# Gate layer and first expert's first layer in three passes of high and low parts, in a cross attention and mixture kernel on eight cores

## The chip, the cores and the metric

The kernel runs on the 8 cores of one Trainium2 chip. Every core computes 14 of the 112 query rows of all 16 batches and reads all contexts and all weights; the cores do not exchange data. The time is that of the device in microseconds (us), for the slowest core. In a profile the engines are PE (TensorE, matrix products), PEld (its weight loads), DVE (VectorE), ACT (ScalarE), POOL (GpSimd) and SP (SyncE, which here issues transfers). L12 is line 12 of the kernel.

## What is computed

The layer norm of `x` makes queries; they attend over a context of 375 rows in 16 heads; the result is added to `x`. Then a mixture follows in which the gate mixes the weights of eight experts, one gate value per position and expert, averaged over the batch:

```python
x = x + _L0_xattn_ref(_layernorm(x), ctx_1024, w_q, b_q, w_kv, b_kv, w_out, b_out)
n = _layernorm(x)                        # transposed: x[b], 256 wide
h = relu(einsum('bsh,oh->bso', n, gW1) + gb1)      # gate layer, 256 x 256
gate = einsum('bsh,eh->bse', h, gW2) + gb2
g = gate.mean(axis=1)                    # a mean over the 16 batches
W1 = einsum('be,eoi->boi', g, eW1); b1 = g @ eb1   # 8 experts, 1024 x 256
W2 = einsum('be,eoi->boi', g, eW2); b2 = g @ eb2
y = relu(einsum('bsi,boi->bso', n, W1) + b1)
x = x + einsum('bsi,boi->bso', y, W2) + b2
```

The kernel never forms the mixed weights: it multiplies the tokens by an expert's gate value and sums the experts' products on PE.

## The kernel before

**Parts.** Most products are not plain fp32. A tensor is split into a high part (a copy to the type fp32r, on ACT or DVE) and a low part (the original less the high part, on POOL or DVE), and a product is three passes: high by high, high by low, low by high. `tile_three` (L288) issues these three matmuls for one tile; `two` (L298, L301) issues them as two, the first of which takes both parts of the right side at once.

**Attention.** Step s of the loops of all engines (s from 2 to 16) works on several batches at once. PE computes the scores of batch s (L1130, 12 matmuls), transposes the probabilities of batch s-1 (`probs_transpose`, L1171, 6) and weighs the context of batch s-2 (`weigh_context`, through `two`; the last batch, 15, through `three` at L288, with 18 matmuls). ACT makes the high part of the context rows (`context_rows_high`, L569), the exponentials (L581) and the high part of the transposed probabilities (L588). DVE takes the maxima (`row_max`, L806), makes the high part of the transposed context (`context_high`, L802), the low part of the probabilities (`probs_low`, L811, which both the next transposes and the weighing wait for) and sums (`sums_out`, L819). POOL makes the low parts of the context: `context_low` (L513) and `context_rows_low` (L518); `weigh_context(b)` waits for the latter. On every engine the order is that of the code.

**Between attention and experts.** The sums of the exponentials are inverted on DVE (`recip_wide` L904, `recip_parts` L912: both read two operands from SBUF) and spread by PE (L1313). PE makes the heads' outputs (L1300) and the output product (L1325), with the row mean as a further column. DVE adds the residual, which gives `x_cent` (L923).

**The gate.** PE transposes `x_cent` (L1122), ACT copies it to `xt_first` (`tokens_copy`, L573), and the two plain fp32 products that the change touches read it: `gate_hidden` (L1335: 2 halves of the tokens x 2 tiles, 256 columns) and `first_expert` (L1345: 8 blocks of 128 hidden rows x 2 tiles, 224 columns). One plain fp32 matmul stands as two records in the trace: 8 and 32 records. Meanwhile DVE computes the layer norm's inverse root in a chain of small steps (L745 statistics, L751 aggregation, L756 to L783), and applies it behind the gate product (`h_gate`, L940). PE issues blocks 0 to 3 of the first expert, waits for ACT's relu of `h_gate` (`gh_done`), sums over the batches (L1362), spreads the root (L1208), issues block 4, spreads the gate (L1370, `rep_mm`), and issues blocks 5 to 7. DVE then makes `gate_rep`, the gated tokens (L967) and their low parts (L974); the low parts of the gated tokens of experts 2 to 4 are made by POOL (L551).

**Experts.** 30 chunks of weights of 512 KB go through four slots: load, high part on ACT (L600), low part on POOL (L557) or DVE (L1029), product on PE (L313 and, from there on, L298 and L301). `first_layer(0, e)` waits for the chunk's low part and for the gated tokens' low part of expert e.

Of the kernel before, what the change touches and what calls it, by code (L numbers as in the profile page):

```python
# [30 lines left out]
F32R = mybir.dt.float32r  # L31
I32 = mybir.dt.int32
ALU = mybir.AluOpType
# [4 lines left out]
P = 128  # L38
B, NQ, C = 16, 112, 256
# [52 lines left out]
def build(nc, x, ctx_t, ctx_n, wq, wkt, wv, wo, bo, gw1, gb1, small, gb2, eb, w1, w2, out):  # L92
    with ExitStack() as stack:
        def sem(name):
            return stack.enter_context(nc.semaphore(name))
# [59 lines left out]
        wo_neg = main.take("wo_neg", [P, IT], F32)  # L155
        wv_raw = main.take("wv_raw", [P, IT, C], F32)
        wv_heads = main.take("wv_heads", [P, IT, 2, C], F32)
        g1_raw = main.take("g1_raw", [P, IT, C], F32)


        at_q = main.at
# [20 lines left out]
        gate_rep = hidden.take("gate_rep", [P, E, NT], F32)  # L182
        b1_t = hidden.take("b1_t", [P, HT + IT, NT], F32)
        b2_t = b1_t[:, HT:HT + IT]
        ht_last = [hidden.take("ht_last_first", [P, ST, 2, TOK], F32R)]

        last = Region(at_wk, main.at)
        cn_last = last.take("cn_last", [P, 2, CH, C], F32R)
        cn_last_raw = last.take("cn_last_raw", [P, CH, C], F32)
        z_raw = last.take("z_raw", [P, FIRST, 2, 512], F32)  # L190

# [59 lines left out]
        wo_step, wo_cent, xb_cent, mean_done = sem("wo_step"), sem("wo_cent"), sem("xb_cent"), sem("mean_done")  # L251
        xt_act, xt_dve, norm_done = sem("xt_act"), sem("xt_dve"), sem("norm_done")
        qt_half = sem("qt_half")
        x_tr, x_copied = sem("x_tr"), sem("x_copied")
        wv_zero, wv_done = sem("wv_zero"), sem("wv_done")
        x_negated = sem("x_negated")
        xb_done, x_aggr, z_loaded = sem("xb_done"), sem("x_aggr"), sem("z_loaded")
        q_mm, q_dve, q_act = sem("q_mm"), sem("q_dve"), sem("q_act")
        qt_mm, qt_high, qt_low = sem("qt_mm"), sem("qt_high"), sem("qt_low")
# [222 lines left out]
        def _(pool):  # L482
# [42 lines left out]
            for s in range(1, B):  # L525
                if s + 2 < B:
                    context_low(s + 2)
                context_rows_low(s)
                if s == 3:
                    pool.wait_ge(masks_set, 2)  # L530
                    pool.tensor_copy(head_rows_r[:], head_rows[:]).then_inc(rows_set, 1)
                if s == 4:
                    pool.memset(wv_heads[:], 0.0).then_inc(wv_zero, 1)
                if s == 6:
                    pool.wait_ge(wv_loaded, 16)
                    pool.wait_ge(wv_zero, 1)
# [25 lines left out]
        def _(act):  # L562
# [7 lines left out]

            def tokens_copy(t):
                act.wait_ge(x_tr, TT + t + 1)
                act.activation(xt_first[:, t], banks[:, XT_BANKS[t], 0:IT * TR].rearrange("p (k r) -> p k r", k=IT), ACT.Copy)\  # L573
                    .then_inc(x_copied, 1)

            def exp(b, half):
                act.wait_ge(max_done, 2 * b + half + 1)
# [66 lines left out]
            for s in range(2, B + 1):  # L644
                if 1 <= s - 1 < B - 1:
                    context_rows_high(s - 1)
                if s < B:
                    exp(s, 0)
                if s in LATE_BATCHES:
                    unit_high(late_unit(s, 0))  # L650
                    unit_high(late_unit(s, 1))
                    exp(s, 1)
                if 0 <= s - 1 < B:
                    probs_high(s - 1)
                if s < B and s not in LATE_BATCHES:
                    exp(s, 1)
                if s == B - 1:
                    context_rows_high(s)
                if s == B:
                    chunk_high(FIRST)  # L660
                    act.wait_ge(rw_done, 1)
                    act.activation(recip_parts[:, 0], recip_wide[:], ACT.Copy).then_inc(rw_high, 1)
                if s == 9:
                    act.wait_ge(wo_step, 1)
                    act.activation(wo_sb[:, :, C], wo_sum[:], ACT.Copy, scale=1.0 / C).then_inc(wo_step, 1)
                    act.activation(wo_neg[:], wo_sum[:], ACT.Copy, scale=-1.0 / C).then_inc(wo_step, 1)
                if s == 12:
# [66 lines left out]
        def _(dve):  # L734
# [135 lines left out]
            for s in range(2, B + 1):  # L870
# [20 lines left out]
                        statistics(x_sb, t)  # L891
                if s == 11:
                    aggregate(x_mean, 2 * TT, x_aggr)
                if s == B:

                    dve.wait_ge(exp_done, 2 * B)
                    dve.reciprocal(recip[:], sums[:]).then_inc(recip_done, 1)
# [26 lines left out]
            dve.wait_ge(cent_done, TT)  # L924
            for t in range(TT):
                statistics(x_cent, t)
            aggregate(mean_var, 3 * TT)

            def mean_out():
# [188 lines left out]
        def _(pe):  # L1118
# [212 lines left out]
                token_transpose(t, cent_done, later_tokens)  # L1331

            def gate_hidden(t):
                for k in range(IT):
                    last = pe.matmul(banks[0:TR, GH_BANKS[t], 0:C], xt_first[:, t, k, :], g1_raw[:, k, :],  # L1335
                                     start=k == 0, stop=k == IT - 1)
                last.then_inc(gh_mm, 1)

            def first_expert(j):

                s, jj = divmod(j, ST)
                if j == ST:
                    pe.wait_ge(mean_done, 1)
                for k in range(IT):
                    last = pe.matmul(banks[:, Z_BANKS[j // 2], (j % 2) * TOK:(j % 2) * TOK + TOK].rearrange("p (t r) -> p t r", t=TT),  # L1345
                                     z_raw[:, s, k, P * jj:P * jj + P], xt_first[:, :, k, :], start=k == 0, stop=k == IT - 1)
                if j % 2 == 1:
                    last.then_inc(z_mm, 1)


            pe.wait_ge(g1_loaded, 16)
            for t in range(TT):
                pe.wait_ge(x_copied, t + 1)
                gate_hidden(t)
            pe.wait_ge(z_loaded, 16 * FIRST)
            for j in range(ST):
                first_expert(j)
            pe.wait_ge(gh_done, TT)
# [148 lines left out]
```

## Time and profile before

| what | value |
|---|---|
| median of 3 runs | 192.97 us (192.51 to 193.11) |
| the profiled execution | 192.84 us |
| its span, slowest core (2) | 191.0 us; all cores 189.9 to 191.0 |
| PE busy, share of the span | 185.0 us, 97% |
| DVE, ACT, POOL busy | 139.5, 99.4, 118.6 us |
| attention's last product ends, PE goes on to the heads' outputs | 93.70 us |
| gate products begin | 101.10 us |
| the gated experts' products begin | 110.57 us |

The time outside the span is 192.84 - 191.0 = 1.84 us. In a row of the timeline the first number is the start in us from the span's start, the second how long the row lasts, `xN` how many instructions it merges, and brackets give the idle time of the engine before it and who ended it. Matmuls overlap, so a merged row over N matmuls gives the distance between them better than the duration of one does.

### The profile page before, as it was taken

To read this page: it belongs to the slowest core of one execution; us is meant where nothing else is said; L and a number is where in the kernel's file an instruction comes from. 1 tells how busy PE (TensorE), PEld (TensorE's weight loads), DVE (VectorE), ACT (ScalarE), POOL (GpSimd) and SP (SyncE) were. 2 spreads that over 40 slices of the span, in tenths; PEclk is the share of its full clock that TensorE was granted. 3 is DMA by queue.
4 is the path that set the end of the run, shared out by engine and by line. 5 is a ranking of instruction groups with operands and counts; after the bars stand their busy time and mean duration, and the time that the engine had idled before them with its cause. 6 is when DMAs were issued, how large, how long until landed. Compare 5 with 4: busy or idle time off the path is not lost.

```text
span 191.0 us, 3517 instructions; the slowest of 8 cores (189.9 to 191.0 us)
## 1 busy us (share of the span) xinstructions
PE 185.0 (97%) x1334; PEld 171.9 (90%) x1334; DVE 139.5 (73%) x249; ACT 99.4 (52%) x185; POOL 118.6 (62%) x76
## 2 busy tenths in 40 slices
PE   6989999999999999999999999999999999999994
PEld 6976798889999999999768999999999999999994
DVE  3567877895998797786828499917707889596962
ACT  2066877666566757767663144744643743526200
POOL 4059287687899887856790459879296442545500
PEclk9999999999999999999999999999999999999999
DMA  7833646958569989950054300473876709784001
GB/s 122 236 129 102 222 98 156 262 179 217 159 183 293 308 232 287 291 190 2 2 206 127 102 8 3 118 217 107 291 248 163 290 9 347 204 292 142 0 3 48
DMA packets 13361, 31.50 MB, mean 165 GB/s; under 512 B 1632, under 2 KB 6688, under 8 KB 13344
## 3 DMA queue, kind: packets, MB, share of 16 engines
q1 hardware_dynamic: 13072, 31.15, 54.1%
q8 instruction: 11, 0.18, 0.3%
q10 hardware_dynamic: 272, 0.13, 0.2%
q14 instruction: 6, 0.05, 0.1%
HBM read 31.04 MB, written 0.23 MB: 164 GB/s over the span
## 4 chain that ended last, share of the span: by engine, by line
PE 93%; DVE 3%; issue 1%; ACT 1%; POOL 0%; POOLq 0%
PE banks L298 28%; PE banks L1130 17%; PE banks L301 14%; PE banks L313 13%; PE banks L1171 5%; PE banks L1196 4%; PE banks L1345 3%; PE banks L1225 3%; PE banks L1300 1%; PE banks L1325 1%; PE banks L1335 1%; PE banks L1214 1%; DVE recip_parts L912 1%; DVE ut L819 1%; ACT pt_parts L588 1%
## 5 line engine op out<-in xcount | busy, mean ns | idle before, releaser
L557 POOL TENSOR_TENSOR w_parts<-raw,w_parts 128x1024 fp32r<-128x1024 f32 x20 | 48.7, 2448 | 29.0 <-ACT w_parts L600 24.2
L600 ACT ACTIVATE w_parts<-raw 128x1024 fp32r<-128x1024 f32 x30 | 31.7, 1058 | 26.7 <-PE banks L301 9.9
L513 POOL TENSOR_TENSOR ct_parts<-ct_raw,ct_parts 128x752 fp32r<-128x752 f32 x15 | 27.4, 1824 | 21.9 <-DVE ct_parts L802 13.7
L298 PE MATMUL banks<-ht_parts,w_parts 128*128 128x448 f32 x112 | 34.8, 373 | 0.0
L1130 PE MATMUL banks<-ct_parts,qt_parts 128*112 128x376 f32 x180 | 34.1, 336 | 0.6 <-DVE qt_parts L824 0.6
L1130 PEld LDWEIGHTS banks<-ct_parts,qt_parts 128*112 128x112 f32 x180 | 30.2, 175 | 1.4 <-DVE qt_parts L824 0.8
L298 PE MATMUL banks<-pt_parts,cn_parts 128*128 128x448 f32 (+1 forms) x90 | 30.7, 389 | 0.5 <-DVE ut L819 0.2
L518 POOL TENSOR_TENSOR cn_parts<-cn_raw,cn_parts 128x768 fp32r<-128x768 f32 x15 | 28.0, 1867 | 2.4 <-ACT cn_parts L569 2.3
L301 PE MATMUL banks<-ht_parts,w_parts 128*128 128x224 f32 x112 | 27.6, 267 | 0.0
L581 ACT ACTIVATE probs<-banks,minus_max 112x375 f32<-112x375 f32 x32 | 18.4, 574 | 13.3 <-DVE minus_max L806 13.3
L1029 DVE TENSOR_TENSOR w_parts<-raw,w_parts 128x1024 fp32r<-128x1024 f32 x10 | 15.8, 1588 | 8.2 <-ACT w_parts L600 8.2
L301 PEld LDWEIGHTS banks<-ht_parts,w_parts 128*128 128x128 f32 x112 | 21.3, 190 | 0.4
L298 PEld LDWEIGHTS banks<-ht_parts,w_parts 128*128 128x128 f32 x112 | 20.1, 188 | 1.4
L301 PE MATMUL banks<-pt_parts,cn_parts 128*128 128x224 f32 (+1 forms) x90 | 19.3, 269 | 0.0
L313 PE MATMUL banks<-gated_parts,w_parts 128*128 128x224 f32 x168 | 19.2, 276 | 0.0
L313 PEld LDWEIGHTS banks<-gated_parts,w_parts 128*128 128x128 f32 x168 | 19.0, 192 | 0.1
L298 PEld LDWEIGHTS banks<-pt_parts,cn_parts 128*128 128x128 f32 (+1 forms) x90 | 16.2, 189 | 2.6 <-issue 2.1
L301 PEld LDWEIGHTS banks<-pt_parts,cn_parts 128*128 128x128 f32 (+1 forms) x90 | 17.1, 190 | 0.8
L811 DVE TENSOR_TENSOR pt_parts<-banks,pt_parts 128x672 fp32r<-128x672 f32 x16 | 13.6, 852 | 5.5 <-ACT pt_parts L588 5.5
L298 PE MATMUL banks<-gated_parts,w_parts 128*128 128x448 f32 x56 | 17.6, 373 | 0.0
L819 DVE TENSOR_REDUCE ut<-banks 128x224 f32<-128x448 f32 x30 | 17.5, 612 | 0.0
L806 DVE TENSOR_REDUCE minus_max<-banks 112x1 f32<-112x375 f32 x32 | 16.5, 538 | 0.5 <-PE banks L1130 0.5
(141 smaller groups left out, 302.2 us busy)
## 6 DMA issues: line engine op xcount, KB each, us to landing
raw<-in_w SPq DMA_DIRECT2D x30, 512.0 KB, 4.7
cn_raw<-in_ctx_n SPq DMA_DIRECT2D x15, 384.0 KB, 5.5
ct_raw<-in_ctx_t SPq DMA_DIRECT2D x15, 375.0 KB, 6.1
z_raw<-in_w SPq DMA_DIRECT2D x2, 512.0 KB, 7.2
cn_last_raw<-in_ctx_n SPq DMA_DIRECT2D x1, 384.0 KB, 6.1
ct_third_raw<-in_ctx_t SPq DMA_DIRECT2D x1, 375.0 KB, 8.4
wq_raw<-in_wq SPq DMA_DIRECT2D x1, 256.0 KB, 3.0
wk_raw<-in_wkt SPq DMA_DIRECT2D x1, 256.0 KB, 5.0
```

The costliest lines, as they stand in the source:

```text
L298: return pe.matmul(banks[:, bank, 0:2 * width], left(0), both, start=first, stop=last)
L301: return pe.matmul(banks[:, bank, 0:width], left(1), right[:, 0], start=False, stop=False)
L313: mm = pe.matmul(out_ap, left(a), right(b), start=first and n == 0, stop=last and n == len(PASSES) - 1, skip_group_check=True)
L513: pool.tensor_tensor(ct_of(b)[:, 1], ct_raw_of(b), ct_of(b)[:, 0], ALU.subtract)\
L518: pool.tensor_tensor(cn_of(b)[:, 1], cn_raw_of(b), cn_of(b)[:, 0], ALU.subtract)\
L557: pool.tensor_tensor(w_parts[:, slot(n), 1], raw[:, slot(n)], w_parts[:, slot(n), 0], ALU.subtract)\
L581: act.activation(probs[:, b % 2, half, 0:NKV], banks[0:ROWS, score_bank(b, half), 0:NKV], ACT.Exp, bias=minus_max[:, b, half:half + 1], ac ...
L600: act.activation(w_parts[:, slot(n), 0], raw[:, slot(n)], ACT.Copy).then_inc(w_high, 1)
L806: dve.tensor_reduce(minus_max[:, b, half:half + 1], banks[0:ROWS, score_bank(b, half), 0:NKV], AX_X, ALU.max, negate=True).then_inc(max_do ...
L819: dve.tensor_reduce(ut[:, k, b, :], banks[:, u_bank(b, k), 0:4 * ROWS].rearrange("p (a r) -> p r a", a=2), AX_X, ALU.add)\
L1029: dve.tensor_tensor(w_parts[:, slot(n), 1], raw[:, slot(n)], w_parts[:, slot(n), 0], ALU.subtract)\
L1130: mm = pe.matmul(banks[0:ROWS, score_bank(b, half), 0:KVE], qt_parts[:, i, k, b, half * ROWS:half * ROWS + ROWS], ct_of(b)[:, j, k, :], st ...
```

## The change

- `xt_first` is no longer read by the two products. ACT copies the transposed tokens to `xt_parts[:, 0]` (fp32r), and DVE makes `xt_parts[:, 1]` from the PSUM bank less that copy, one instruction for each half of the tokens, between the statistics and the aggregation.
- ACT makes the high part of the gate weights (128x512) in step 11, and those of the first expert's two chunks (128x1024 each) in steps 13 and 14, before the other extra work of those steps.
- DVE makes the gate weights' low part in step 14 and the low part of the second chunk in step 15; both stand ahead of `probs_low(s - 1)`. POOL makes the low part of the first chunk in step 14, between `context_rows_low(14)` and `context_rows_low(15)`.
- `gate_hidden` issues 3 x 2 matmuls for each half of the tokens (12 x 256 columns in all, where there were 4 plain ones), `first_expert` 3 x 2 for each block (48 x 224 columns, where there were 16 plain ones).

The added lines ahead of the statistics stand, in this order, in the programs of POOL (behind `context_rows_low(s)`), ACT (behind `exp(s, 1)`, two of them) and DVE (behind `row_max(s, 1)`).

```diff
+                if s == 14:
+                    pool.wait_ge(z_high_done, 1)
+                    pool.tensor_tensor(z_low[:, 0], z_raw[:, 0], z_high[0][:], ALU.subtract).then_inc(z_low_done, 1)
...
+                if s in (13, 14):
+                    act.wait_ge(z_loaded, 16 * FIRST)
+                    act.activation(z_high[s - 13][:], z_raw[:, s - 13], ACT.Copy).then_inc(z_high_done, 1)
+                if s == 11:
+                    act.wait_ge(g1_loaded, 16)
+                    act.activation(g1_high[:], g1_raw[:], ACT.Copy).then_inc(g1_high_done, 1)
...
+                if s == 14:
+                    dve.wait_ge(g1_high_done, 1)
+                    dve.tensor_tensor(g1_low[:], g1_raw[:], g1_high[:], ALU.subtract).then_inc(g1_low_done, 1)
+                if s == 15:
+                    dve.wait_ge(z_high_done, 2)
+                    dve.tensor_tensor(z_low[:, 1], z_raw[:, 1], z_high[1][:], ALU.subtract).then_inc(z_low_done, 1)
...
             for t in range(TT):
                 statistics(x_cent, t)
+            for t in range(TT):
+                dve.wait_ge(xt_high, t + 1)
+                dve.tensor_tensor(xt_parts[:, 1, t], banks[:, XT_BANKS[t], 0:IT * TR].rearrange("p (k r) -> p k r", k=IT),
+                                  xt_parts[:, 0, t], ALU.subtract).then_inc(xt_low, 1)
             aggregate(mean_var, 3 * TT)
...
             def gate_hidden(t):
-                for k in range(IT):
-                    last = pe.matmul(banks[0:TR, GH_BANKS[t], 0:C], xt_first[:, t, k, :], g1_raw[:, k, :],
-                                     start=k == 0, stop=k == IT - 1)
+                parts = (g1_high, g1_low)
+                for n, (a, b) in enumerate(((0, 0), (1, 0), (0, 1))):
+                    if b == 1:
+                        pe.wait_ge(xt_low, t + 1)
+                    for k in range(IT):
+                        last = pe.matmul(banks[0:TR, GH_BANKS[t], 0:C], xt_parts[:, b, t, k, :], parts[a][:, k, :],
+                                         start=n == 0 and k == 0, stop=n == 2 and k == IT - 1)
                 last.then_inc(gh_mm, 1)
...
+                parts = (z_high[s][:], z_low[:, s])
                 for k in range(IT):
-                    last = pe.matmul(banks[:, Z_BANKS[j // 2], (j % 2) * TOK:(j % 2) * TOK + TOK].rearrange("p (t r) -> p t r", t=TT),
-                                     z_raw[:, s, k, P * jj:P * jj + P], xt_first[:, :, k, :], start=k == 0, stop=k == IT - 1)
+                    last = tile_three(pe, banks[:, Z_BANKS[j // 2], (j % 2) * TOK:(j % 2) * TOK + TOK].rearrange("p (t r) -> p t r", t=TT),
+                                      lambda a: parts[a][:, k, P * jj:P * jj + P], lambda b: xt_parts[:, b, :, k, :],
+                                      first=k == 0, last=k == IT - 1)
```

POOL at the end of attention, in the kernel before: the low parts of the context rows of batches 13 and 14 (x2), those of batch 15 (`cn_last`), then those of the first weight chunks.

```order
L513 TENSOR_TENSOR ct_parts<-ct_raw,ct_parts 128x752 [waits ct_high]
L518 TENSOR_TENSOR cn_parts<-cn_raw,cn_parts 128x768 [waits cn_high] x2
L518 TENSOR_TENSOR cn_last<-cn_last_raw,cn_last 128x768 [waits cn_high]
L557 TENSOR_TENSOR w_parts<-raw,w_parts 128x1024 [waits w_high] x3
L557 TENSOR_TENSOR w_parts<-raw,w_parts 128x1024 [waits w_high,root_diag_done]
```

The same place in the changed kernel:

```order
L524 TENSOR_TENSOR ct_parts<-ct_raw,ct_parts 128x752 [waits ct_high]
L529 TENSOR_TENSOR cn_parts<-cn_raw,cn_parts 128x768 [waits cn_high] x2
L542 TENSOR_TENSOR z_low<-z_raw,z_high_110 128x1024 [waits z_high_done]
L529 TENSOR_TENSOR cn_last<-cn_last_raw,cn_last 128x768 [waits cn_high]
L571 TENSOR_TENSOR w_parts<-raw,w_parts 128x1024 [waits w_high] x3
L571 TENSOR_TENSOR w_parts<-raw,w_parts 128x1024 [waits w_high,root_diag_done]
```

`z_low` stands in front of the low part of the last batch's context rows.

DVE at the end of attention, in the kernel before, from step 15 on (maxima of batch 15, low probabilities of batch 14, sums of batch 13, then step 16 and the inverted sums):

```order
L806 TENSOR_REDUCE minus_max<-banks 112x1 [waits sc_mm0]
L806 TENSOR_REDUCE minus_max<-banks 112x1 [waits sc_mm1]
L811 TENSOR_TENSOR pt_parts<-banks,pt_parts 128x2x3x112 [waits pt_high]
L819 TENSOR_REDUCE ut<-banks 128x224 [waits pv_mm] x2
L897 RECIPROCAL recip<-sums 112x32 [waits exp_done]
L811 TENSOR_TENSOR pt_parts<-banks,pt_parts 128x2x3x112 [waits pt_high]
L904 TENSOR_TENSOR recip_wide<-recip,at_position 112x448 [waits position_set,recip_done]
L819 TENSOR_REDUCE ut<-banks 128x224 [waits pv_mm] x2
L912 TENSOR_TENSOR recip_parts<-recip_wide,recip_parts 112x448 [waits rw_high]
```

The same place in the changed kernel:

```order
L826 TENSOR_REDUCE minus_max<-banks 112x1 [waits sc_mm0]
L826 TENSOR_REDUCE minus_max<-banks 112x1 [waits sc_mm1]
L919 TENSOR_TENSOR z_low<-z_raw,z_high_111 128x1024 [waits z_high_done]
L831 TENSOR_TENSOR pt_parts<-banks,pt_parts 128x2x3x112 [waits pt_high]
L839 TENSOR_REDUCE ut<-banks 128x224 [waits pv_mm] x2
L923 RECIPROCAL recip<-sums 112x32 [waits exp_done]
L831 TENSOR_TENSOR pt_parts<-banks,pt_parts 128x2x3x112 [waits pt_high]
L930 TENSOR_TENSOR recip_wide<-recip,at_position 112x448 [waits position_set,recip_done]
L839 TENSOR_REDUCE ut<-banks 128x224 [waits pv_mm] x2
L938 TENSOR_TENSOR recip_parts<-recip_wide,recip_parts 112x448 [waits rw_high]
```

A subtraction of 128x1024 with both operands in SBUF stands in front of the low probabilities of batch 14.

## Rows read from the trace of the kernel before

**Rows 1.** The page: granted clock in 40 slices, and the chain that ended last

```profile
PEclk9999999999999999999999999999999999999999
PE 93%; DVE 3%; issue 1%; ACT 1%; POOL 0%; POOLq 0%
```

**Rows 2.** Waits of PE, 75 to 130 us: in total, times, longest

```profile
PE banks L1335 <- ACT xt_first L573: 0.2, 1, 0.2
```

**Rows 3.** Timeline of PE, gate stage: start, us, engine, line, what

```profile
101.10 1.95 PE L1335 MATMUL banks<-g_raw,xt_first 128*112 128x256 f32 x8 [0.17 <-ACT xt_first L573]
102.89 3.19 PE L1345 MATMUL banks<-xt_first,z_raw 128*128 128x224 f32 x16
105.92 0.96 PE L1362 MATMUL banks<-at_position,h_gate 112*128 112x14 f32 x8
...
108.02 0.59 PE L1370 MATMUL banks<-gate_prod,ones 128*128 128x112 f32 x4
108.45 2.45 PE L1345 MATMUL banks<-xt_first,z_raw 128*128 128x224 f32 x12
...
110.57 19.22 PE L313 MATMUL banks<-gated_parts,w_parts 128*128 128x224 f32 x168
```

**Rows 4.** Timeline of DVE, gate stage

```profile
100.50 0.75 DVE L745 BATCH_NORM_STATS2 stats<-x_cent 112x6 f32<-112x256 f32 x2
...
103.33 0.88 DVE L940 SCALAR_TENSOR_TENSOR h_gate<-banks,root,gb_row 112x256 f32<-112x256 f32 x2
...
109.88 0.69 DVE L974 TENSOR_TENSOR gated_parts<-gated,gated_parts 128x224 fp32r<-128x224 f32 x2 [0.16 <-ACT gated_parts L700]
```

**Rows 5.** Timeline of ACT, batch 14's context rows, then the gate's relu

```profile
84.96 0.85 ACT L569 ACTIVATE cn_parts<-cn_raw 128x768 fp32r<-128x768 f32 x1 [0.71 <-DMA cn_raw<-in_ctx_n]
...
103.84 0.81 ACT L694 ACTIVATE h_gate<-h_gate 112x256 f32<-112x256 f32 x2 [2.52 <-DVE h_gate L940]
```

**Rows 6.** Timeline of PE, end of attention

```profile
89.02 0.77 PE L1171 MATMUL banks<-ident,probs 112*128 112x112 f32 x6
...
91.55 2.23 PE L288 MATMUL banks<-pt_parts,cn_last 128*128 128x224 f32 x18
...
94.77 0.68 PE L1313 MATMUL banks<-recip_parts,head_rows_r 112*128 112x448 f32 x2
```

**Rows 7.** Timeline of DVE, end of attention

```profile
83.73 0.86 DVE L811 TENSOR_TENSOR pt_parts<-banks,pt_parts 128x672 fp32r<-128x672 f32 x1 [0.90 <-ACT pt_parts L588]
...
86.68 0.55 DVE L806 TENSOR_REDUCE minus_max<-banks 112x1 f32<-112x375 f32 x1 [0.47 <-PE banks L1130]
88.02 0.86 DVE L811 TENSOR_TENSOR pt_parts<-banks,pt_parts 128x672 fp32r<-128x672 f32 x1 [0.79 <-ACT pt_parts L588]
...
91.36 0.61 DVE L904 TENSOR_TENSOR recip_wide<-recip,at_position 112x448 f32<-112x448 f32 x1
...
92.96 1.75 DVE L912 TENSOR_TENSOR recip_parts<-recip_wide,recip_parts 112x448 fp32r<-112x448 f32 x1
```

**Rows 8.** Timeline of POOL, end of attention

```profile
85.89 1.85 POOL L518 TENSOR_TENSOR cn_parts<-cn_raw,cn_parts 128x768 fp32r<-128x768 f32 x1 [2.08 <-ACT cn_parts L569]
89.35 1.84 POOL L518 TENSOR_TENSOR cn_last<-cn_last_raw,cn_last 128x768 fp32r<-128x768 f32 x1 [1.61 <-ACT cn_last L569]
91.58 2.64 POOL L557 TENSOR_TENSOR w_parts<-raw,w_parts 128x1024 fp32r<-128x1024 f32 x1 [0.40 <-ACT w_parts L600]
```

**Rows 9.** Timeline of POOL and DVE, 111 to 118 us

```profile
111.80 4.21 POOL L551 TENSOR_TENSOR gated_parts<-gated,gated_parts 128x448 fp32r<-128x448 f32 x2 [4.80 <-ACT gated_parts L700]
111.86 3.13 DVE L1041 TENSOR_TENSOR mixed<-eb_sb,gate_rep 128x1120 f32<-128x1120 f32 x1
116.22 1.15 POOL L551 TENSOR_TENSOR gated_parts<-gated,gated_parts 128x448 fp32r<-128x448 f32 x1 [0.20 <-ACT gated_parts L700]
```

**Rows 10.** Low parts of the chunks by line: duration ns min/median/max, first and last start

```profile
L1029 DVE TENSOR_TENSOR w_parts<-raw,w_parts x10: 1212/1221/2221, 130.8 to 179.3; 128x1024 fp32r<-128x1024 f32 x10
L557 POOL TENSOR_TENSOR w_parts<-raw,w_parts x20: 2346/2400/3210, 91.6 to 176.8; 128x1024 fp32r<-128x1024 f32 x20
```

More of the change, by code:

```diff
@@ L157, in build @@
         wv_heads = main.take("wv_heads", [P, IT, 2, C], F32)
+        at_g1 = main.at
         g1_raw = main.take("g1_raw", [P, IT, C], F32)
+        g1_low = Region(at_g1, main.at).take("g1_low", [P, IT, C], F32R)
+        xt_parts = main.take("xt_parts", [P, 2, TT, IT, TR], F32R)
         at_q = main.at
@@ L184, in build @@
         b2_t = b1_t[:, HT:HT + IT]
+        at_spare = hidden.at
         ht_last = [hidden.take("ht_last_first", [P, ST, 2, TOK], F32R)]
+        spare = Region(at_spare, hidden.at)
         last = Region(at_wk, main.at)
@@ L189, in build @@
         cn_last_raw = last.take("cn_last_raw", [P, CH, C], F32)
+        at_z = last.at
         z_raw = last.take("z_raw", [P, FIRST, 2, 512], F32)
+        z_low = Region(at_z, last.at).take("z_low", [P, FIRST, 2, 512], F32R)
+        z_high = [last.take("z_high0", [P, 2, 512], F32R), spare.take("z_high1", [P, 2, 512], F32R)]
+        g1_high = spare.take("g1_high", [P, IT, C], F32R)
         at_qt = main.at
@@ L253, in build @@
         qt_half = sem("qt_half")
-        x_tr, x_copied = sem("x_tr"), sem("x_copied")
+        x_tr = sem("x_tr")
         wv_zero, wv_done = sem("wv_zero"), sem("wv_done")
         x_negated = sem("x_negated")
+        xt_high, xt_low, z_high_done, z_low_done, g1_high_done, g1_low_done = (
+            sem("xt_high"), sem("xt_low"), sem("z_high_done"), sem("z_low_done"), sem("g1_high_done"), sem("g1_low_done"))
         xb_done, x_aggr, z_loaded = sem("xb_done"), sem("x_aggr"), sem("z_loaded")
@@ L572, in tokens_copy @@
                 act.wait_ge(x_tr, TT + t + 1)
-                act.activation(xt_first[:, t], banks[:, XT_BANKS[t], 0:IT * TR].rearrange("p (k r) -> p k r", k=IT), ACT.Copy)\
-                    .then_inc(x_copied, 1)
+                act.activation(xt_parts[:, 0, t], banks[:, XT_BANKS[t], 0:IT * TR].rearrange("p (k r) -> p k r", k=IT), ACT.Copy)\
+                    .then_inc(xt_high, 1)
             def exp(b, half):
@@ L1343, in first_expert @@
                     pe.wait_ge(mean_done, 1)
+                parts = (z_high[s][:], z_low[:, s])
                 for k in range(IT):
-                    last = pe.matmul(banks[:, Z_BANKS[j // 2], (j % 2) * TOK:(j % 2) * TOK + TOK].rearrange("p (t r) -> p t r", t=TT),
-                                     z_raw[:, s, k, P * jj:P * jj + P], xt_first[:, :, k, :], start=k == 0, stop=k == IT - 1)
+                    last = tile_three(pe, banks[:, Z_BANKS[j // 2], (j % 2) * TOK:(j % 2) * TOK + TOK].rearrange("p (t r) -> p t r", t=TT),
+                                      lambda a: parts[a][:, k, P * jj:P * jj + P], lambda b: xt_parts[:, b, :, k, :],
+                                      first=k == 0, last=k == IT - 1)
                 if j % 2 == 1:
                     last.then_inc(z_mm, 1)
-            pe.wait_ge(g1_loaded, 16)
+            pe.wait_ge(g1_low_done, 1)
             for t in range(TT):
-                pe.wait_ge(x_copied, t + 1)
+                pe.wait_ge(xt_high, t + 1)
                 gate_hidden(t)
-            pe.wait_ge(z_loaded, 16 * FIRST)
+            pe.wait_ge(z_low_done, FIRST)
             for j in range(ST):
```

## Prediction

> **What bounds the kernel now.** I read the chain of work that ended last first: PE is 93% of it, and the granted clock is at nine tenths or more, its upper level of 2.4 GHz, in all 40 slices [rows 1]. Then PE's waits over 75 to 130 us, the stretch that the change touches: one wait, 0.2 us, for the copy of the tokens [rows 2]. So PE never stands still here, and a matmul less is a gain only if what PE then comes to is ready earlier too. The timelines show how close that is. At the end of attention PE starts the last weighing at 91.55 [rows 6]; one of its inputs is the low part of batch 15's context rows, which POOL has at 89.35 + 1.84 = 91.19 [rows 8]: a slack of 0.4 us. And L1313 starts at 94.77 [rows 6], at once behind the second half of the inverted sums, 92.96 + 1.75 = 94.71 on DVE [rows 7]: there DVE already sets the time.
>
> **How two engines share SBUF.** This decides the case, so first the rows. DVE's `mixed` starts at 111.86, 0.06 us behind the first of two POOL subtractions (1.15 us alone), and lasts 3.13 us; the two POOL subtractions last 4.21 us together, where 2 x 1.15 = 2.30 would do [rows 9]. That fits one order only: POOL's first to 112.95, then DVE's for 2.0 us to 114.99, then POOL's second to 116.0, though it stood ready. So an instruction of DVE with both operands in SBUF and one of POOL run one after the other, whole, and the one that already waits gets the next turn. The inverted sums show it as well: L912 has the 112x448 of L904 (0.61 us), but takes 1.75 and ends 0.49 behind POOL's chunk, which ends at 91.58 + 2.64 = 94.22 [rows 7, 8]. DVE's low part of a chunk takes 1.2 us alone and up to 2.2 with POOL at work, POOL's 2.35 to 3.2 [rows 10]. Operations that read PSUM (maxima, low probabilities, sums) show no such stretch.
> The Trainium skill says the same on the page SBUF — State Buffer, in "Who interferes with whom": a DVE instruction with two SBUF inputs contends with a GpSimd instruction that reads SBUF, and whichever has the ports first blocks the other fully. By that rule the added subtractions queue behind each other and the time rises; without it they would fit beside the other work. The trace agrees with the rule.
>
> **What PE saves in the gate stage.** 168 matmuls of 224 columns in parts run in 19.22 us, so one costs (19.22 - 0.28) / 167 = 0.113 us. The plain fp32 products: 16 records from 102.89 to 105.92, 0.19 each; 8 records of 256 columns from 101.10 to 102.89, 0.224 each [rows 3].
> - Gate layer: 12 matmuls of 256 columns. I scale 0.113 by columns to 0.128 (between 0.113 and 0.224): 1.53 against 1.79, saves 0.26.
> - First expert, blocks 0 to 3: 24 x 0.113 = 2.71 against 3.03, saves 0.32. Block 4: 0.68 against 0.76, saves 0.08. Blocks 5 to 7: 18 x 0.113 = 2.03 against 12 x 0.19 = 2.28, saves 0.25.
> Together 0.91. Against it stands DVE: two subtractions of 128x224 (0.69 for the same shape, L974 [rows 4]) stand ahead of the aggregation, so the inverse root and `h_gate` come 0.6 to 0.7 later behind the statistics. The gate's relu, which PE waits for behind block 3, ended at 103.84 + 0.81 = 104.65 [rows 5]; it moves to 105.3. PE came at 105.92 and comes now at 105.92 - 0.58 = 105.34. It meets it to the hundredth: no wait, but nothing left. From there `rep_mm` comes 0.58 + 0.08 = 0.66 earlier, and with it the gated tokens. DVE's low part for the first experts' products began at 109.88, its first half ended near 110.25, and PE began at 110.57 [rows 3, 4]: PE's 0.91 could be used in full there. But expert 3 needs POOL's second low part, ready at 111.80 + 4.21 = 116.01 [rows 9], and PE comes to it at 110.57 + 48 x 0.113 = 116.0. That one moves with the gate by 0.66, so 0.66 is what stays. Bounds: 0.91 (nothing but PE counts) and 0.2 (DVE's two steps cost 0.5 more than taken). From 116 us on PE runs without a gap to the end [rows 1 to 3], so what is won is kept. Value taken: **-0.7**.
>
> **What the parts cost at the end of attention.** All times on the old scale.
> - ACT: three more copies. A copy of 128x768 takes 0.85 [rows 5]; 128x1024 at most 1.1, 128x512 about 0.6. In steps 11 and 13 I take them as covered by ACT's idle time before the next context rows or maxima (0.71 us in step 14's place, and POOL, which they feed, is idle for 2.08 and 1.61 us later [rows 5, 8]); what they cost without that cover is at most their own 0.6 and 1.1 in POOL's start. In step 14 the copy ends near 85.1 and batch 14's context rows start there instead of at 84.96: 0.15 late, so POOL's low part of them runs 86.05 to 87.9 instead of 85.89 to 87.74 [rows 8].
> - DVE, step 14: the gate weights' low part, half of the 1.2 us of a chunk [rows 10], falls into the 0.90 us of idle time ahead of 83.73 [rows 7], but may find POOL at batch 13's rows, 1.84 us long. I take its end at 84.35, 0.6 into DVE's next instruction, so batch 13's low probabilities are 0.6 late, the first maximum of batch 15 is 0.45 late, the second (86.68, released by PE) not at all. PE has the slack: 0.
> - DVE, step 15: the chunk's low part is ready to start at 86.68 + 0.55 = 87.2 [rows 7], finds POOL at work until 87.9, and then takes 1.1: to 89.0. The low probabilities of batch 14 start there and not at 88.02 [rows 7], and PE's transposes of batch 15 (89.02 [rows 6]), which wait for them, come at about 89.9: a stall of 0.85.
> - POOL, step 14: its chunk's low part (2.3) is ready at 87.9 but has to let DVE go first: 89.0 to 91.3. Then batch 15's rows, 1.84: to 93.1. PE's last weighing, at 92.4 after the stall just told, waits until 93.15 instead of 91.55: **+1.6**, the 0.85 within it.
> - Then `recip_wide` on DVE has waited for POOL and runs 93.1 to 93.65; POOL's first chunk 93.65 to 96.0; then L912's 0.5 behind it: 96.5 instead of 94.71. L1313 and all behind it is 1.6 to 1.8 late. Value taken: **+1.7**. Bounds: 0.4 (DVE and POOL side by side, below) and 2.8 (POOL's chunk goes ahead of `recip_wide`: 2.35 more for it, less the overlap with the weighing).
> The sum: +1.7 - 0.7 = +1.0. The profiled execution of 192.84 becomes 193.8; on the median of 192.97, 0.13 above it, that is 194.0.
>
> **The rivals.**
> - *Side by side.* If the subtractions of DVE and POOL did not exclude each other, the chunk on DVE would end at 88.4, the transposes would be 0.2 late, POOL's chunk would run 87.9 to 90.2 and batch 15's rows to 92.05: the weighing 0.5 late, L1313 0.35 late as the weighing and not DVE is last. +0.4 - 0.7: 192.7, not slower. It decides if the blocked instructions are an accident of their places. Against it stand rows 7 to 10. The skill's rule above, from that section, is the opposite of this rival.
> - *All hidden.* As before, and POOL's chunk too is absorbed: -0.7, 192.3. POOL's added 2.3 us would have to fit into its idle 1.61 us ahead of 89.35 and the 0.4 of slack [rows 8], 2.0 in all, with DVE's chunk never in its way. Little speaks for it.
> - *The wrong turn.* POOL takes its next instruction at 93.1 before DVE's waiting one: +2.8 - 0.7, 195.1. Rows 9 speak against it; had POOL kept every turn from 87.9 on, DVE's chunk would start at 94.4, and the time would be near 199.
> - *The gate gives nothing back.* DVE's two steps on the root's path cost more than 0.7, or the products of parts are not at 0.113: saved 0.2 instead of 0.7, 194.5.
>
> PE now has stalls of 0.85 and 0.75 us in a stretch where it had none. The clock never fell in this profile [rows 1], and I give a fall no price of its own; it would lie above the range.
>
> **How the numbers follow.** Forecast 194.0 (chance 0.60, of which 0.07 for a cost so low that it is within 0.3%); side by side 192.7 (0.12, within 0.3%, a little of it below); all hidden 192.3 (0.05, faster); the wrong turn 195.1 (0.11) and the gate gives nothing 194.5 (0.12), both slower. 0.3%, or 0.6 us, is about what a measurement of this kernel can tell from no change. Slower: 0.53 + 0.11 + 0.12 = 0.76. Within: 0.07 + 0.10 = 0.17. Faster: 0.07. The range reaches from the side by side case, with 0.1 below, to the wrong turn: 192.6 to 195.2.
>
> **What would show it.** In the profile after: DVE's chunk (L919) lasting about 1.8 us, not 1.2, and ending where POOL's next begins; POOL's chunk (L542) recorded with over 3 us or starting near 89; the transposes at 89.9, L288 at 93.1 and L1313 at 96.5, with waits of PE for L831 and L529 that were not there; then, from L1313 to the first product of the gated experts, 15.8 us before, 14.9 to 15.1 after; the first expert's matmuls 0.113 us apart. It is wrong if L288 starts before 92.3, or if the gate stage gives back over 1 us.

## The result and the profile after

| | before | after |
|---|---|---|
| median | 192.89 us (22 runs) | 193.56 us (22 runs) |
| profiled execution | 192.84 us | 193.24 us |
| its span, slowest core | 191.0 us | 191.5 us |

The ratio is 1.0039, with a 95% interval of 1.0021 to 1.0057: slower by 0.7 us. Medians are over all executions, ratios and intervals over those in which no core ran at a lowered clock; this matters for one run below (all three moved: 192.36, and 192.19 without its two slowed executions). The page of the changed kernel, granted clock and chain that ended last, has less of PE in it than [rows 1], and POOL with 6% where it had 0%:

```profile
PEclk9999999999999999999999999999999999999999
PE 86%; POOL 6%; ACT 2%; DVE 2%; issue 1%; DVEq 0%; ACTq 0%; POOLq 0%
```

The waits of PE from 75 to 130 us answer to [rows 2]. Two are new, both at the end of attention:

```profile
PE banks L299 <- POOL cn_last L529: 0.6, 1, 0.6
PE banks L1201 <- DVE pt_parts L831: 0.4, 1, 0.4
PE banks L1369 <- ACT xt_parts L587: 0.2, 1, 0.2
```

Timeline of PE of the changed kernel at the same places as [rows 6] and [rows 3]:

```profile
89.53 0.77 PE L1201 MATMUL banks<-ident,probs 112*128 112x112 f32 x6 [0.41 <-DVE pt_parts L831]
...
92.81 2.24 PE L299 MATMUL banks<-pt_parts,cn_last 128*128 128x224 f32 x18 [0.60 <-POOL cn_last L529]
...
95.94 0.68 PE L1343 MATMUL banks<-recip_parts,head_rows_r 112*128 112x448 f32 x2
...
102.27 0.46 PE L1369 MATMUL banks<-g_high,xt_parts 128*112 128x256 f32 x2 [0.17 <-ACT xt_parts L587]
...
106.47 0.96 PE L1398 MATMUL banks<-at_position,h_gate 112*128 112x14 f32 x8
...
110.94 11.28 PE L324 MATMUL banks<-gated_parts,w_parts 128*128 128x224 f32 x96
```

The loss lies ahead of L1343: the transposes are 0.51 us later than before, the last weighing 1.26, the spreading of the inverted sums 1.17. (The two profiles show different cores, 2 and 0. A distance within each core is free of that: from the last group of 12 score matmuls, 84.44 and 84.41 in the cores shown, to the spreading of the sums it took 10.33 or 10.34 us in all eight cores before. In the changed kernel it takes 11.52 to 11.54 in five cores, 11.63 in one, and 12.00 and 12.03 in the cores 5 and 7: a loss of 1.2 us, and of 1.7 in two cores.) The gain lies behind it: from L1343 to the first gated product it takes 110.94 - 95.94 = 15.00 us, and took 110.57 - 94.77 = 15.80. So +1.17 and -0.80; of the 0.80, 0.10 is lost again in the gated experts' products, which last 19.32 us (168 matmuls) and lasted 19.22. That leaves +0.47 in the two profiles, whose spans differ by 0.5. The medians differ by 0.67; where the other 0.2 comes from is not shown, the cores with a loss of 1.7 are one possibility, as the time is that of the slowest core.

Timeline of DVE and of POOL at the end of attention, the answer to [rows 7] and [rows 8]:

```profile
82.55 1.36 DVE L916 TENSOR_TENSOR g_low<-g_raw,g_high 128x512 fp32r<-128x512 f32 x1
...
87.11 1.51 DVE L919 TENSOR_TENSOR z_low<-z_raw,z_high 128x1024 fp32r<-128x1024 f32 x1
88.55 0.84 DVE L831 TENSOR_TENSOR pt_parts<-banks,pt_parts 128x672 fp32r<-128x672 f32 x1
...
91.88 1.27 DVE L930 TENSOR_TENSOR recip_wide<-recip,at_position 112x448 f32<-112x448 f32 x1
...
94.13 1.75 DVE L938 TENSOR_TENSOR recip_parts<-recip_wide,recip_parts 112x448 fp32r<-112x448 f32 x1
```

```profile
85.70 1.84 POOL L529 TENSOR_TENSOR cn_parts<-cn_raw,cn_parts 128x768 fp32r<-128x768 f32 x1 [2.34 <-ACT cn_parts L583]
87.50 3.37 POOL L542 TENSOR_TENSOR z_low<-z_raw,z_high 128x1024 fp32r<-128x1024 f32 x1
90.82 1.84 POOL L529 TENSOR_TENSOR cn_last<-cn_last_raw,cn_last 128x768 fp32r<-128x768 f32 x1
92.61 2.79 POOL L571 TENSOR_TENSOR w_parts<-raw,w_parts 128x1024 fp32r<-128x1024 f32 x1
```

They are to be read as one queue (a chunk is the low part of one of the first expert's two weight chunks). DVE's chunk starts at 87.11, POOL is at work until 87.54, DVE's ends at 88.62, 1.08 behind that. POOL's chunk is recorded from 87.50 with 3.37 us, where a chunk takes 2.4 alone [rows 10]: it ends at 90.87, which is 2.25 behind DVE's end. Then batch 15's rows to 92.66, and at 92.81 PE may go on. `recip_wide` waits with DVE from 91.88, and ends 0.49 behind POOL; POOL's next chunk (2.79, not 2.4) waits for it in turn; `recip_parts` waits for that one. DVE's low probabilities, with one operand in a PSUM bank and one in SBUF, are not in this queue: they run from 88.55 for 0.84 us beside POOL's chunk, and took 0.86 from 88.02 when POOL was idle [rows 7, 8].

### The profile page after: what moved, and what is told of

Read it like the earlier page. It is cut to its first block, busy times and chain, and to the rows that moved or that the text cites. A ratio compares the mean times of both kernels' runs of the same rounds, so it can differ in the third digit from the quotient of the medians.

```text
span 191.5 us, 3565 instructions; the slowest of 8 cores (190.4 to 191.5 us)
## 1 busy us (share of the span) xinstructions
PE 184.3 (96%) x1354; PEld 171.3 (89%) x1354; DVE 140.7 (73%) x253; ACT 102.4 (53%) x188; POOL 121.5 (63%) x77
## 4 chain that ended last, share of the span: by engine, by line
PE 86%; POOL 6%; ACT 2%; DVE 2%; issue 1%; DVEq 0%; ACTq 0%; POOLq 0%
PE banks L309 27%; PE banks L1160 15%; PE banks L312 13%; PE banks L324 12%; PE banks L1226 4%; PE banks L1201 4%; PE banks L1255 3%; POOL gated_parts L565 2%; POOL z_low L542 2%; PE banks L1330 2%; PE banks L299 1%; PE banks L1355 1%; PE banks L1244 1%; POOL cn_parts L529 1%; POOL cn_last L529 1%
## 5 line engine op out<-in xcount | busy, mean ns | idle before, releaser
L1059 DVE TENSOR_TENSOR w_parts<-raw,w_parts 128x1024 fp32r<-128x1024 f32 x10 | 14.5, 1457 | 8.9 <-ACT w_parts L614 8.9
L826 DVE TENSOR_REDUCE minus_max<-banks 112x1 f32<-112x375 f32 x32 | 17.0, 542 | 3.5 <-PE banks L1160 3.4
```

Of the source, the lines that this page charges most:

```text
L826: dve.tensor_reduce(minus_max[:, b, half:half + 1], banks[0:ROWS, score_bank(b, half), 0:NKV], AX_X, ALU.max, negate=True).then_inc(max_do ...
L1059: dve.tensor_tensor(w_parts[:, slot(n), 1], raw[:, slot(n)], w_parts[:, slot(n), 0], ALU.subtract)\
```

## The experiments

The theory: an instruction of DVE with both operands in SBUF and one of POOL exclude each other and take turns, so the added subtractions lengthen one queue that the last batch's weighing waits for; the gate stage itself gains. The first rival is that the parts are all but hidden, or cost through ACT's copies, and the loss has another place. The second is that DVE's and POOL's busy time counts, each for itself, and not their exclusion. Each run below was measured beside the kernel before, and its ratio is to that kernel. "Changed" stands for the changed kernel.

**The parts alone.** The parts are made at their places, the gate stage stays plain, and DVE makes no low part of the tokens (the first expert is changed like the gate layer).

```diff
-                act.activation(xt_parts[:, 0, t], banks[:, XT_BANKS[t], 0:IT * TR].rearrange("p (k r) -> p k r", k=IT), ACT.Copy)\
+                act.activation(xt_first[:, t], banks[:, XT_BANKS[t], 0:IT * TR].rearrange("p (k r) -> p k r", k=IT), ACT.Copy)\
...
+                    last = pe.matmul(banks[0:TR, GH_BANKS[t], 0:C], xt_first[:, t, k, :], g1_low[:, k, :].bitcast(F32),
+                                     start=k == 0, stop=k == IT - 1)
```

> The weights' parts are made as in the changed kernel, at the same places, but the gate stage keeps its plain fp32 products and there is no low part of the tokens; the plain products read the low parts' memory, so the values of that stage are not the reference's. Theory (the made parts cost 1.2 us at the end of attention, the three passes give 0.8 back): about +1.2 us on the kernel before, 194.1, ratio 1.006; the last weighing about 1.3 late, the gate stage as long as before, 15.8 us from the spreading of the sums to the gated experts. Rival (the parts are nearly hidden and the loss comes from the gate stage or from run to run spread): 192.9 to 193.3, ratio at most 1.002.

Measured: 194.12 us, ratio 1.0057 (1.0038 to 1.0075). Timeline of PE:

```profile
89.67 0.76 PE L1197 MATMUL banks<-ident,probs 112*128 112x112 f32 x6 [0.41 <-DVE pt_parts L831]
...
92.95 2.24 PE L299 MATMUL banks<-pt_parts,cn_last 128*128 128x224 f32 x18 [0.61 <-POOL cn_last L529]
...
96.09 0.67 PE L1339 MATMUL banks<-recip_parts,head_rows_r 112*128 112x448 f32 x2
...
111.89 6.38 PE L324 MATMUL banks<-gated_parts,w_parts 128*128 128x224 f32 x53
```

The same two waits as in the changed kernel, and 111.89 - 96.09 = 15.80 us for the gate stage, as before. By the medians the run can't be told from the changed kernel (the intervals overlap); the trace shows the whole loss at the end of attention and none of the gain. So the loss has no other place.

**No low parts of the weights.** The three subtractions go, ACT's copies and all matmuls stay.

```diff
-                if s == 14:
-                    pool.wait_ge(z_high_done, 1)
-                    pool.tensor_tensor(z_low[:, 0], z_raw[:, 0], z_high[0][:], ALU.subtract).then_inc(z_low_done, 1)
...
-                parts = (z_high[s][:], z_low[:, s])
+                parts = (z_high[s][:], z_high[s][:])
```

> The changed kernel without the three subtractions that make the weights' low parts (the high parts stand in for them, so that stage computes other values); ACT's three copies and all matmuls of the three passes stay. Theory: the last weighing starts within 0.1 us of where it did before and nothing is lost, the gate stage keeps its 0.8: 192.1, ratio 0.996. Rival (the copies on ACT, or the new order of waits, cost the time): at or above the kernel before, 192.9 to 193.6, ratio 1.000 to 1.004.

Measured: 192.20 us, ratio 0.9964 (0.9952 to 0.9976). The only wait of PE left from 75 to 130 us is the old one of 0.2; L1334 starts at 94.83 and the gated products at 109.82, 14.99 later. ACT's three copies are hidden, and the three subtractions account for the loss: the two kernels differ otherwise only in that PE reads the high parts in the place of the low ones, and their medians differ by 1.36 us. With this the first rival falls. (The copy of step 14 is not free, but absorbed: in seven cores before, POOL began batch 14's rows 1.18 or 1.19 us behind the start of the last scores, in five cores of the changed kernel 1.29 or 1.30.)

**DVE's chunk moved.** It goes to where DVE waits for the heads' outputs.

```diff
-                if s == 15:
-                    dve.wait_ge(z_high_done, 2)
-                    dve.tensor_tensor(z_low[:, 1], z_raw[:, 1], z_high[1][:], ALU.subtract).then_inc(z_low_done, 1)
...
             dve.tensor_tensor(recip_parts[:, 1], recip_wide[:], recip_parts[:, 0], ALU.subtract).then_inc(rw_low, 1)
+            dve.wait_ge(z_high_done, 2)
+            dve.tensor_tensor(z_low[:, 1], z_raw[:, 1], z_high[1][:], ALU.subtract).then_inc(z_low_done, 1)
```

> The changed kernel with one subtraction moved: the second chunk's low part on DVE goes behind the low part of the inverted sums, where DVE waits 1.7 us for the heads' outputs; POOL's stays. Theory of turns: POOL's chunk no longer lets DVE go first (87.5 to 89.9), batch 15's rows end at 91.7, the last weighing starts at 91.7 instead of 92.8, the spreading of the sums at 95.05 instead of 95.95; so 0.9 us less than the changed kernel: 192.7, ratio 0.999. Rival (POOL's added 2.3 us is what costs, wherever DVE's stands): at most 0.3 us less, 193.3, ratio 1.002.

Measured: 192.84 us, ratio 0.9982 (0.9966 to 0.9999). POOL's chunk is back at its own length:

```profile
86.24 1.84 POOL L529 TENSOR_TENSOR cn_parts<-cn_raw,cn_parts 128x768 fp32r<-128x768 f32 x1 [1.88 <-ACT cn_parts L583]
88.03 2.39 POOL L542 TENSOR_TENSOR z_low<-z_raw,z_high 128x1024 fp32r<-128x1024 f32 x1
90.37 1.86 POOL L529 TENSOR_TENSOR cn_last<-cn_last_raw,cn_last 128x768 fp32r<-128x768 f32 x1
```

The time fell by 0.7, near the 0.9 expected and more than the 0.3 that the rival allowed. In four of the eight cores PE now waits 0.16 or 0.17 for POOL's rows of batch 15, and nowhere else at the end of attention. In the core shown a wait of 0.35 is left ahead of the transposes: the gate weights' low part took 1.92 us on DVE there (82.99 to 84.91, POOL at work from 82.51), which pushed the maxima of batch 15 back; a late transfer had delayed DVE there before that (1.83 us of idle time).

**POOL's chunk moved alone.** It goes ahead of batch 14's context rows; DVE's stays.

```diff
                     context_low(s + 2)
+                if s == 14:
+                    pool.wait_ge(z_high_done, 1)
+                    pool.tensor_tensor(z_low[:, 0], z_raw[:, 0], z_high[0][:], ALU.subtract).then_inc(z_low_done, 1)
                 context_rows_low(s)
```

> The changed kernel with POOL's subtraction alone moved ahead of batch 14's context rows; DVE's stays in step 15. Theory of turns: POOL's chunk runs 83.9 to 86.2, batch 14's rows 86.2 to 88.05, DVE's chunk waits for that and ends at 89.05, the transposes start at 89.95 (0.4 later than in the changed kernel), the last weighing at 92.5 (0.3 earlier), the spreading of the sums at 95.7: only 0.3 less than the changed kernel, 193.3, ratio 1.002. Rival (POOL's chunk ahead of the last rows is the whole cost): the time falls by 1.2 to 192.3, ratio 0.997.

Measured: 193.34 us, ratio 1.0034 (1.0014 to 1.0054), which can't be told from the changed kernel. The whole cost sits at DVE now, in the slowest core more than expected:

```profile
87.64 2.48 DVE L919 TENSOR_TENSOR z_low<-z_raw,z_high 128x1024 fp32r<-128x1024 f32 x1
```

```profile
87.19 1.84 POOL L529 TENSOR_TENSOR cn_parts<-cn_raw,cn_parts 128x768 fp32r<-128x768 f32 x1
```

PE waits 1.73 us ahead of its transposes (91.04) there, and no longer for POOL. Five of the other cores show what was forecast: 1.95 to 1.97 us for DVE's chunk, a wait of 0.85 to 0.87, and the spreading of the sums 0.2 us earlier than in the changed kernel (0.3 forecast). POOL's chunk ahead of the last rows is not the cause on its own.

**Both moved.**

> DVE's chunk moved as in the run before, and POOL's chunk one step earlier in its order, ahead of batch 14's context rows, where POOL waits 2.3 us for ACT. Theory: no stall of PE at the end of attention, the last weighing and the spreading of the sums where they were before, the gate stage keeps its 0.8: 192.1, ratio 0.996, faster than both kernels. Rival (POOL's chunk there delays batch 14's rows to 88.0 and with them the weighing of batch 14, or DVE's chunk delays the heads' outputs): a new wait of 0.3 to 0.6, 192.5 to 192.8.

Measured: 192.20 us, ratio 0.9971 (0.9957 to 0.9985): faster than both kernels. In the cores 0, 2, 3, 5 and 6 only the old wait of 0.2 is left. The slowest core of the profile, 7, had a late transfer (2.31 us of DVE's idle time for batch 15's context). There PE waited 0.29 for DVE's low probabilities right behind that transfer, and 0.75 behind the gate weights' low part.

**All three moved.** The gate weights' low part goes to POOL, behind batch 14's context rows.

> Both chunks' low parts moved as in the run with both moved, and the gate weights' low part from DVE (step 14, where it waits for POOL and takes 1.4 us) to POOL, behind batch 14's context rows, where POOL waits 1.3 us. Theory: on undisturbed cores nothing changes against both moved, since it had no stall there; where a transfer is late, DVE has more room: 192.1, ratio 0.996, at most 0.2 less than with both moved. Rival: POOL has no room, batch 15's rows and the last weighing are late by 0.3 or more, 192.6, ratio 0.998.

Measured: 192.36 us, ratio 0.9964 (0.9944 to 0.9984). As expected no difference from both moved that can be told. In seven of eight cores the end of attention is as short as before. In the slowest one the rival came true, POOL is full: z_low, batch 14's rows, `g_low` (1.31 us) and batch 15's rows follow each other from 84.89 to 92.17, and PE waits 0.3 for the last. That core, too, had a late transfer (2.50 us of DVE's idle time).

**One operand instead of two.** The disputed property: in the changed kernel, DVE's subtraction becomes a sum of about the same length with one operand in SBUF. The kind of operation and the size of its output change with it (128x2 in place of 128x1024).

```diff
-                    dve.tensor_tensor(z_low[:, 1], z_raw[:, 1], z_high[1][:], ALU.subtract).then_inc(z_low_done, 1)
+                    dve.tensor_reduce(stand_in[:], z_raw[:, 1], AX_X, ALU.add).then_inc(z_low_done, 1)
```

> The changed kernel, but in the place of DVE's subtraction of the second chunk (two operands in SBUF, 128x1024) stands a sum over the same 128x1024 values with one operand in SBUF, about as long; the high part stands in for that low part, so blocks 4 to 7 of the first expert are other values. Theory (two operands in SBUF and a POOL instruction exclude each other): DVE starts at once, 87.1 to 88.3, POOL's chunk is not pushed back (87.5 to 89.9, 2.4 long and not 3.4), the transposes wait at most 0.1, the last weighing starts near 91.8 instead of 92.8: 0.8 less than the changed kernel, 192.7, ratio 0.999. Rival (it is DVE's added busy time as such that delays the low probabilities): no difference, 193.5, ratio 1.004.

Measured: 192.54 us, ratio 0.9977 (0.9964 to 0.9989), 1.0 less than the changed kernel (0.8 expected). Both engines' rows, each at its own length beside the other:

```profile
87.56 1.20 DVE L920 TENSOR_REDUCE stand_in<-z_raw 128x2 f32<-128x1024 f32 x1
```

```profile
86.21 1.83 POOL L530 TENSOR_TENSOR cn_parts<-cn_raw,cn_parts 128x768 fp32r<-128x768 f32 x1 [1.87 <-ACT cn_parts L584]
88.01 2.37 POOL L543 TENSOR_TENSOR z_low<-z_raw,z_high 128x1024 fp32r<-128x1024 f32 x1
```

DVE starts in the middle of POOL's first, is done in 1.20, and POOL's second is not lengthened (2.37, where it was 3.37). DVE's 1.20 us are those of a subtraction alone (1.21 [rows 10]), and most of the loss is gone. That it is not the kind of operation shows in the changed kernel itself, where the low probabilities, a subtraction too, are not held up beside POOL (0.84 us). A wait of 0.76 is left in this core, behind a late transfer (2.14 us of DVE's idle time) and a gate weights' low part of 1.94 us.

The distance from the last group of scores to the spreading of the sums, as above, puts the runs side by side:

| kernel | median of the eight cores | all eight |
|---|---|---|
| before | 10.33 | 10.33 to 10.34 |
| changed | 11.54 | 11.52 to 12.03 |
| parts alone | 11.53 | 11.51 to 11.55 |
| no low parts of the weights | 10.33 | 10.32 to 10.69 |
| POOL's chunk moved alone | 11.32 | 11.31 to 12.18 |
| DVE's chunk moved | 10.59 | 10.56 to 11.25 |
| one operand instead of two | 10.59 | 10.56 to 11.26 |
| both moved | 10.34 | 10.33 to 11.19 |

Of the 1.2 us, 0.95 go when DVE's chunk leaves the place or no longer has two operands in SBUF: that is the exclusion. The other 0.25 stay as long as POOL's chunk stands ahead of batch 15's rows: that is POOL's busy time by itself, and so much of the second rival is right.

**The tokens' low part twice.**

```diff
+            for t in range(TT):
+                dve.tensor_tensor(xt_first[:, t], banks[:, XT_BANKS[t], 0:IT * TR].rearrange("p (k r) -> p k r", k=IT),
+                                  xt_parts[:, 0, t], ALU.subtract)
             aggregate(mean_var, 3 * TT)
```

> The changed kernel with the two subtractions of the tokens' low part on DVE issued a second time into unused memory, so the root's chain is another 0.6 us later. Theory (PE and the gate's relu meet within 0.2 us at the sum over the batches, 106.47 against 106.29): PE gets a wait of about 0.45 there and the whole time rises by as much: 194.0, ratio 1.006; with it, the two subtractions that the change added used up slack only, and cost nothing themselves. Rival (what the gate stage gives is set by PE's work alone, or by POOL's low part of the third expert's tokens): no difference, 193.5, ratio 1.004.

Measured: 193.88 us, ratio 1.0051 (1.0038 to 1.0063). Waits of PE:

```profile
PE banks L1401 <- ACT h_gate L714: 0.3, 1, 0.3
...
PE banks L324 <- POOL gated_parts L565: 0.2, 1, 0.2
```

The wait for the gate's relu appears, and the sum over the batches comes 106.93 - 95.94 = 10.99 us behind the spreading of the sums, 10.53 in the changed kernel: 0.46, as expected; by the gated products it is 0.55 in all eight cores. So in the changed kernel the two subtractions use up slack, all but 0.2 us of it. The wait of 0.2 for POOL's low part does not come from this edit, it is there in the changed kernel too (next run). The medians differ by 0.3 and the intervals overlap, so the sign is the trace's to show and the size in the whole time stays loose.

**The bias product moved.** On top of all three moved, `mixed` goes behind the gated tokens of expert 4.

```diff
+            tokens_gated(4)
             dve.wait_ge(eb_loaded, 16)
             dve.tensor_tensor(mixed[:], eb_sb[:].unsqueeze(2).to_broadcast([P, HT + IT, NT, E]),
...
-            tokens_gated(4)
```

> The kernel with all three subtractions moved, and one more exchange on DVE: the product that mixes the experts' biases (128x1120, two operands in SBUF) goes behind the gated tokens of expert 4, so that it no longer gets the turn between POOL's low parts of the tokens of experts 2 and 3. Theory (in the changed kernel PE waits there for POOL, so part of the gate stage's gain is not kept): POOL's two low parts last 2.3 instead of 4.2 us, PE runs through expert 3 without a gap, 0.2 to 0.25 less: 192.0, ratio 0.995. Rival (DVE, 1.1 us later from there on, is late with the low part of expert 5's tokens, which had about 0.9 of slack): the gain goes again, 192.2 to 192.5, ratio 0.996 to 0.998.

Measured: 192.17 us, ratio 0.9955 (0.9941 to 0.9968), the lowest of all, though its step from all three moved (0.9964) is within the intervals. The trace shows the mechanism. POOL, then PE:

```profile
111.35 2.26 POOL L568 TENSOR_TENSOR gated_parts<-gated,gated_parts 128x448 fp32r<-128x448 f32 x2 [3.63 <-ACT gated_parts L723]
```

```profile
110.01 19.02 PE L324 MATMUL banks<-gated_parts,w_parts 128*128 128x224 f32 x168
```

POOL's pair takes 2.26 us and not 4.21 [rows 9], and the 168 matmuls 19.02, where it was 19.32 in the changed kernel and 19.22 before. The starts of the single matmuls, 0.11 us apart otherwise, show where. In the changed kernel one step at expert 3 is 0.41 us (116.21 to 116.62) and the next 0.18; before, two steps there were 0.18 (115.98 and 116.16); in this run there is none. So POOL's low part held PE up by 0.36 us in the changed kernel and by 0.14 already before, without an entry among the waits of these two cores.

## Why the prediction was right, and where it was off

- **Direction, place and mechanism of the loss: right.** 193.56 lies in the stated range and is slower beyond the interval. The turns came in the order forecast: DVE's chunk before POOL's, POOL's before batch 15's rows, `recip_wide` before POOL's next chunk. The Trainium skill's rule (SBUF — State Buffer, "Who interferes with whom") that two SBUF inputs on DVE and a reading GpSimd instruction block each other agrees with the trace of the changed kernel, where DVE's chunk ends 1.08 us behind POOL's rows and POOL's chunk takes 3.37; its statement there that a `tensor_reduce` never contends on this chip agrees with the run with one operand, 1.20 beside 2.37 us.
- **The cost at the end of attention, +1.7: mis-sized, it was +1.2** (and 1.7 in two cores, which the prediction did not single out). DVE's chunk ended at 88.62 and not 89.0, batch 15's rows at 92.66 and not 93.1, L938 at 95.88 and not 96.5. Most of it is the first number: POOL began batch 14's rows at 85.70, where 86.05 was taken. That came from a single core of the profile before, the slowest, where a late transfer held ACT up: POOL began these rows 1.45 us behind the last scores there, and 1.18 or 1.19 in the other seven. The delay by ACT's copy was there, near 0.1 where 0.15 was taken. From the start of batch 14's rows to the last weighing the forecast has 7.10 us (86.05 to 93.15), and the trace 7.11 (85.70 to 92.81). The rest is a tenth here and there: the prediction took the instructions of the queue end to end, but a POOL chunk needed 2.25 behind DVE, not 2.3 to 2.35.
- **The stall of the transposes, 0.85: was 0.5** in the core shown, for the same reason. DVE's chunk was recorded with 1.51 us there, where about 1.8 were named as a sign.
- **The gate weights' low part at 0: right in the changed kernel's shown core, not in general.** In cores with a late transfer PE stood still for 0.35 to 0.76 us behind it (the runs with DVE's chunk moved, both moved, and one operand), and in the cores 5 and 7 of the changed kernel the transposes waited 0.88 and 0.94 instead of 0.41. How much of that is the transfer's own is not separated: the run without the low parts has a stall of 0.25 in such a core.
- **The gain of the gate stage, -0.7: right in size.** 0.66 was to stay behind expert 3, and 0.70 did: 0.80 up to the gated products, less the 0.10. The 0.80 is by the recorded starts, and these hide part of it: before, the first gated matmul is recorded at 110.57, only 0.02 behind the start of the last plain fp32 record, and the next one 0.27 later. Counting 0.15 of that to the plain products, the gain there was 0.95 (forecast 0.91) and the added loss at expert 3 0.36 - 0.14 = 0.22 (forecast 0.25): the mechanism was as forecast. A term was off where it did no harm: DVE's two steps put the gate's relu 0.48 us later behind the statistics, not 0.6 to 0.7. So it did not meet PE with nothing left, but was ready 0.18 us earlier, at 105.48 + 0.81 = 106.29.
- **The rivals.** *Side by side* would have given 192.7; the run with one operand comes close to that world, 192.54. *All hidden* would have given 192.3, and the parts were not hidden: without them it is 192.20. *The wrong turn* was seen in no hand-over of any trace. *The gate gives nothing back* would have left 0.2 of the gain, and 0.80 came. The clock stayed at nine tenths or more in all slices through the stalls.

## What to carry to other kernels

For instructions of DVE with two operands in SBUF, DVE and POOL are one queue: cost an added instruction on either against the idle time of both together, and look at who is handed the next turn, since it can push back an instruction that its own engine would have had room for. Before placing preparation work "in an earlier stage", find what that stage's end waits for; here two or three subtractions, moved by one step or one gap each, turned +0.4% into -0.3 to -0.4% (-0.45% with the bias product moved as well). And take such margins from several cores, as the slowest core of a profile may be slow exactly there.

## What the runs showed of the hardware that was not expected

- A POOL instruction that was next in order and ready let the waiting DVE instruction go first at every hand-over seen (87.54 and 92.66 in the changed kernel; 112.95 before, worked out from [rows 9]). In the cores of all traces there are 77 such hand-overs from 60 us on, and none went the other way.
- A hold-up of PE can lie inside a row of merged matmuls and in no list of waits: the 0.36 us at expert 3 of the changed kernel show only in the starts of single matmuls, or when the total of the 168 matmuls (19.32 us) is set against the same group in a run without it (19.02). Such a total is rough: 0.15 of the 0.20 us by which 19.22 exceeds 19.02 stand at the start of the group, behind the last plain fp32 matmul.
